# Running the mixer behind the tiles of both edge layers, two node tiles at a time

**Trace summary.** How to read it: one execution, slowest core, us unless ns; L and a number is a source line. 1 busy time by engine, 2 the same in 40 slices (tenths; PEclk the granted TensorE clock), 3 DMA queues, 4 the chain that set the end, 5 groups by cost and what they waited for, 6 DMA issues and landing times. The chain is left out here.

```text
span 2336.8 us, 30199 instructions
## 1 busy us (share of the span) xinstructions
PE 1636.0 (70%) x7854; PEld 1030.0 (44%) x7854; DVE 1439.7 (62%) x4226; ACT 673.4 (29%) x2135; POOL 990.0 (42%) x986
## 2 busy tenths in 40 slices
PE   1179788605777777674635888988987880699996
PEld 1068333203443444442422455655655550666654
DVE  8965999925777777777215556466555465532322
ACT  2246111004466456544310011112111110123332
POOL 0010000057777777740047777556555200045553
PEclk9999999856678667767655878888977975589998
DMA  2043001134444444440154545344434308223332
GB/s 73 0 141 109 26 30 42 35 116 122 124 123 125 141 123 125 141 60 3 38 175 135 172 131 142 102 118 131 124 95 120 47 2 277 59 46 59 53 56 30
DMA packets 116983, 220.46 MB, mean 94 GB/s; under 512 B 30830, under 2 KB 79580, under 8 KB 113628
## 3 DMA queue, kind: packets, MB, share of 16 engines
q0 software_dynamic: 51584, 125.44, 22.6%
q1 hardware_dynamic: 45814, 71.65, 9.2%
q10 hardware_dynamic: 19430, 21.51, 2.8%
HBM read 190.98 MB, written 28.47 MB: 94 GB/s over the span
## 5 line engine op out<-in xcount | busy, mean ns | idle before, releaser
L904 POOL DMA_INDIRECT rows_h<-table,src_col x840 | 832.7, 991 | 870.3 <-POOLq L123 509.8
L1192 PE MATMUL ps_o<-rows_h,to_dst 128*128 128x260 f32 (+1 forms) x1680 | 626.3, 495 | 153.8 <-DVE acc L1048 81.1
L1048 DVE TENSOR_TENSOR acc<-acc,ps_o 128x260 f32 (+1 forms) x840 | 355.2, 423 | 271.3 <-PE ps_o L1192 220.3
L1192 PEld LDWEIGHTS ps_o<-rows_h,to_dst 128*128 128x128 f32 x1680 | 345.1, 234 | 326.7 <-issue 189.2
L1098 ACT ACTIVATE rows_h<-rows_h 128x64 f32<-128x64 f32 x1260 | 301.7, 332 | 0.0
L1030 DVE TENSOR_SCALAR to_dst<-iota_row,dst_col,weight 128x128 f32<-128x128 f32 x420 | 142.9, 354 | 21.2 <-issue 14.8
L790 PE MATMUL ps_src<-upto 128*128 128x420 f16 x400 | 124.9, 343 | 38.1 <-DVE upto L513 5.1
L1811 POOL DMA_INDIRECT out<-y_out,into_i x56 | 88.2, 1575 | 110.7 <-DVE y_out L1952 93.9
L513 DVE TENSOR_SCALAR upto<-tile,order 128x420 f16<-128x420 f16 x400 | 129.9, 325 | 0.0
L1024 DVE TENSOR_SCALAR to_dst<-iota_row,dst_col 128x128 f32<-128x128 f32 x420 | 118.3, 294 | 18.3 <-issue 14.3
L511 DVE TENSOR_SCALAR upto<-iota,lo,src_mid 128x128 f16<-128x128 f16 x400 | 123.8, 310 | 0.0
(11 more groups left out here) (479 smaller groups left out, 2486.8 us busy)
## 6 DMA issues: line engine op xcount, KB each, us to landing
dst_b<-dst_row SPq DMA_DIRECT2D x24, 1120.0 KB, 6.5
rows_h<-table,src_col POOLq DMA_INDIRECT x840
cnt<-lo_row SPq DMA_DIRECT2D x20, 640.0 KB, 3.9
ffn_w<-in_L_ffn_W ACTq DMA_DIRECT2D x2, 4096.0 KB, 29.8
mix_xg<-xn_rows ACTq DMA_DIRECT2D x12, 514.0 KB, 4.2
table<-on_lo SPq DMA_DIRECT2D x25, 130.0 KB, 2.0
table<-tabrow SPq DMA_DIRECT2D x25, 129.0 KB, 2.3
xn_rows<-by_run SPq DMA_DIRECT2D x5, 642.5 KB, 4.6
```

Of the source, the lines that this page charges most:

```text
L904: pool.indirect_dma_start(rows[:, t % ROWS, :], None, table, bass.IndirectOffsetOnAxis(k["src_col"][:, t:t + 1], 0)).then_inc(gathered[t / ...
L1048: dve.tensor_tensor(at, at, ps_o[t % OUTS][:, 0:W], ALU.add).then_inc(S["added"], 1)
L1192: pe.matmul(ps_o[t % OUTS][:, 0:W], to_dst[:, t % RING, :], rows[:, t % ROWS, :], start=True, stop=True).then_inc(S["summed"], 1)
```

**Old kernel.**

| what | value |
|---|---|
| median of 3 runs | 2333.94 us (2331.91 to 2334.95) |
| the profiled execution | 2338.52 us, span 2336.8 us |
| TensorE matmuls busy | 1636.0 us, 70% of the span |
| VectorE busy | 1439.7 us, 62% |
| GpSimd busy | 990.0 us, 42% |
| ScalarE busy | 673.4 us, 29% |
| gathers of both layers, on GpSimd | 840, 832.7 us busy |
| totals of both layers, on TensorE | 1680 instructions (two a tile), 626.3 us busy |

**Computes.**

```python
def reference(x, src, dst, ...):
    xn = _layernorm(x)
    # gnn: two attention layers over the edges
    h = relu(layernorm(gat(xn, W1, heads=4, ch=64)))
    g = gat(h, W2, heads=1, ch=256)
    # gat: e = leaky_relu(es[src] + ed[dst]); softmax of e over the edges of one dst; sum of h[src] * alpha by dst
    # mixer: reads xn only
    t = layernorm(xn) @ Wx + bx                # 8 heads of 32
    q = softmax(t @ Wq, axis=-1); k = softmax(t @ Wk, axis=nodes); v = t @ Wv
    fx = (q @ (k.T @ v)) @ Wo + bo + xn
    m = gelu(layernorm(fx) @ W1 + b1) @ W2 + b2 + fx     # 256 -> 1024 -> 256
    x = x + g + m
    return x + top2_of_8_experts(layernorm(x))
```

**Modification.** The mixer object is made once, around both edge layers, and its slots are numbered through both (0 to 839). Its three PSUM banks (two `up`, one `dn`, where there were two) are held over both layers, so layer 1 has three output banks in place of four and joins its small banks; layer 2 has four in place of three. Layer 1 takes over the preparation schedule of layer 2. A group is two node tiles, 13 groups, one every 58 edge tiles from slot 76. The softmax setup waits for its own load only.

```diff
-GT = 4
+GT = 2
...
-        with ExitStack() as layer:
-            acc = alloc(layer)("acc1", [P, NT, C + HEADS1])
-            edge_layer(nc, a, 1, HEADS1, C + HEADS1, k, k["ed1"], acc, table1, alloc, sems, dst_row, side, mixed)
-            between_layers(nc, a, k, acc, alloc, sems, table2)
-        with ExitStack() as layer:
-            acc = alloc(layer)("acc2", [P, NT, C + 2])
-            edge_layer(nc, a, 2, 1, C + 2, k, k["ed2"], acc, table2, alloc, sems, dst_row, side, mixed)
-            experts(nc, a, k, acc, alloc, sems, mixed, out)
+        acc = alloc(top)("acc", [P, NT, C + HEADS1])
+        with ExitStack() as beside:
+            mixer = Mixer(nc, a, k, beside, alloc(beside), sems(beside), side, mixed)
+            edge_layer(nc, 1, HEADS1, C + HEADS1, k, k["ed1"], acc[:], table1, alloc, sems, dst_row, mixer)
+            between_layers(nc, a, k, acc[:], alloc, sems, table2)
+            edge_layer(nc, 2, 1, C + 2, k, k["ed2"], acc[:, :, 0:C + 2], table2, alloc, sems, dst_row, mixer)
+        experts(nc, a, k, acc[:, :, 0:C + 2], alloc, sems, mixed, out)
...
-        OUTS = 4 if wide else 3
+        OUTS = 3 if wide else 4
         ps_o = [pt(f"ps_o{y}") for y in range(OUTS)]
+        ps_run = pt("ps_run")
         if wide:
-            ps_x, ps_ed, ps_s, ps_m = pt("ps_x"), pt("ps_ed"), pt("ps_s"), pt("ps_m")
-            END_R, IN_L, IN_R, SCALE = 64, 128, 192, 256
-            at_x, at_find, at_ends, at_carry, at_most, at_scale = 1, 2, 3, 5, 7, 10
-            at_max, at_chain, at_join, at_logits, at_old = 2, 4, 6, 8, 9
-            mixer = None
+            ps_x = pt("ps_x")
+            ps_m, ps_ed, ps_s = ps_x, ps_run, ps_run[:, 3 * H * K:]
         else:
-            ps_run = pt("ps_run")
             ps_x, ps_ed, ps_m, ps_s = ps_run, ps_run[:, P:P + 3 * K], ps_run[:, P + 3 * K:P + 4 * K], ps_run[:, P + 4 * K:]
...
+        at_x, at_find, at_ends, at_carry, at_most, at_scale = 6, 1, 8, 10, 12, 15
+        at_max, at_chain, at_join, at_logits, at_old = 7, 9, 11, 13, 14
+        slot0 = (layer - 1) * TILES
...
-                        if mixer and i < K:
-                            mixer.dve_slot(dve, own, t)
+                        if i < K:
+                            mixer.dve_slot(dve, own, slot0 + t)
...
-                        if mixer:
-                            mixer.pe_slot(pe, c * K + i)
+                        mixer.pe_slot(pe, slot0 + c * K + i)
...
-    BEGIN, PITCH = 64, 50
+    BEGIN, PITCH = 76, 58
...
-        self.up, self.dn = (pt("ps_up0"), pt("ps_up1")), (pt("ps_dn0"), pt("ps_dn1"))
+        self.up, self.dn = (pt("ps_up0"), pt("ps_up1")), (pt("ps_dn"),)
...
         if t == 12:
-            dve.wait_ge(S["w_in"], 16 * self.loads)
+            dve.wait_ge(S["qk_in"], 16)
```

More of the change, by code:

```diff
@@ L828, in _, with edge_layer @@
                 last_.then_inc(S["wide_turned"], 1)
-def edge_layer(nc, a, layer, H, W, k, ed, acc, table, alloc, sems, dst_row, side, mixed):
+def edge_layer(nc, layer, H, W, k, ed, acc, table, alloc, sems, dst_row, mixer):
     with ExitStack() as st:
@@ L856, in pt @@
             return st.enter_context(nc.psum_tensor(f"{name}_{layer}", [P, 512], F32))
-        OUTS = 4 if wide else 3
+        OUTS = 3 if wide else 4
         ps_o = [pt(f"ps_o{y}") for y in range(OUTS)]
+        ps_run = pt("ps_run")
         if wide:
-            ps_x, ps_ed, ps_s, ps_m = pt("ps_x"), pt("ps_ed"), pt("ps_s"), pt("ps_m")
-            END_R, IN_L, IN_R, SCALE = 64, 128, 192, 256
-            at_x, at_find, at_ends, at_carry, at_most, at_scale = 1, 2, 3, 5, 7, 10
-            at_max, at_chain, at_join, at_logits, at_old = 2, 4, 6, 8, 9
-            mixer = None
+            ps_x = pt("ps_x")
+            ps_m, ps_ed, ps_s = ps_x, ps_run, ps_run[:, 3 * H * K:]
         else:
-            ps_run = pt("ps_run")
             ps_x, ps_ed, ps_m, ps_s = ps_run, ps_run[:, P:P + 3 * K], ps_run[:, P + 3 * K:P + 4 * K], ps_run[:, P + 4 * K:]
[L868 to L871, removed]
+        END_R, IN_L, IN_R, SCALE = K, 2 * K, 2 * K + H, 2 * K + 2 * H
+        at_x, at_find, at_ends, at_carry, at_most, at_scale = 6, 1, 8, 10, 12, 15
+        at_max, at_chain, at_join, at_logits, at_old = 7, 9, 11, 13, 14
+        slot0 = (layer - 1) * TILES
         names = ("sum_own", "acc_zero", "ed_split", "onehot_in", "edge_set", "ed_found", "ends_set", "x_turned", "ends_turned",
@@ L895, in _ @@
                     sp.dma_start(dst_b[:], dst_rows[c:c + 1, :].to_broadcast([P, K * P])).then_inc(dst_in, 16)
-                    if mixer and c == 0:
+                    if wide and c == 0:
                         mixer.sp_loads(sp)
@@ L910, in _ @@
                 link = own.link
-                dve.memset(acc[:], 0.0).then_inc(S["acc_zero"], 1)
+                dve.memset(acc, 0.0).then_inc(S["acc_zero"], 1)
                 own.did(dve.memset(carry[:, :, 0:1], -BIG))
@@ L968, in logits @@
                     dve.wait_ge(gathered[c % 2], 16 * K * (c // 2 + 1))
-                    if not wide:
-                        dve.wait_ge(S["most_turned"], c + 1)
+                    dve.wait_ge(S["most_turned"], c + 1)
                     link(dve.tensor_reduce(edv[:], ps_ed[:, 0:K * H * 3].rearrange("p (t h w) -> p t h w", h=H, w=3), AX.X, ALU.add))
@@ L1048, in add @@
                     dve.tensor_tensor(at, at, ps_o[t % OUTS][:, 0:W], ALU.add).then_inc(S["added"], 1)
-                if mixer:
+                if wide:
                     mixer.dve_start(dve)
@@ L1105, in _ @@
                             weigh(c + 1)
-                        if mixer:
-                            mixer.act_slot(act, c * K + i)
-                if mixer:
+                        mixer.act_slot(act, slot0 + c * K + i)
+                if not wide:
                     mixer.act_end(act)
@@ L1200, in _, with __init__, pt @@
                             prepare(c + 1, i - STEP)
-                        if mixer:
-                            mixer.pe_slot(pe, c * K + i)
+                        mixer.pe_slot(pe, slot0 + c * K + i)
 class Mixer:
-    BEGIN, PITCH = 64, 50
-    def __init__(self, nc, a, k, sb, s, pt, side, mixed):
+    BEGIN, PITCH = 76, 58
+    def __init__(self, nc, a, k, stack, sb, s, side, mixed):
+        def pt(name):
+            return stack.enter_context(nc.psum_tensor(name, [P, 512], F32))
         self.nc, self.a, self.k, self.side, self.mixed = nc, a, k, side, mixed
@@ L1228, in __init__ @@
         self.AT, self.kvr = sb("mix_AT", [P, CC, QK]), sb("mix_kvr", [QK, 1])
-        self.u, self.mask, self.A = (self.res[0:QK, x, 0:C] for x in range(3))
+        self.u, self.mask, self.A = self.res[0:QK, 0, 0:C], self.res[0:QK, 1, 0:C], self.fx[0:QK, 0, 0:C]
         self.halves, self.gap, self.mv = sb("mix_halves", [P, GT, 6]), sb("mix_gap", [P, GT]), sb("mix_mv", [P, GT, 2])
         self.std, self.rstd = sb("mix_std", [P, GT]), sb("mix_rstd", [P, GT])
-        self.up, self.dn = (pt("ps_up0"), pt("ps_up1")), (pt("ps_dn0"), pt("ps_dn1"))
-        names = ("zeroed", "w_in", "blk_in", "um_in", "valid", "kmax", "kmax_turned", "diag", "kmax_b", "less", "exp", "ek", "summed",
+        self.up, self.dn = (pt("ps_up0"), pt("ps_up1")), (pt("ps_dn"),)
+        names = ("zeroed", "qk_in", "own", "w_in", "blk_in", "um_in", "valid", "kmax", "kmax_turned", "diag", "kmax_b", "less", "exp", "ek", "summed",
                  "a", "a_turned", "at", "prod", "ko", "q_turned", "qT", "attn", "fx", "var", "std", "hn", "turned", "hnT", "up", "gelu", "down",
@@ L1238, in __init__ @@
         self.groups = [range(t, min(t + GT, NT)) for t in range(0, NT, GT)]
-        self.loads = 11
+        self.loads = 10
     def at(self, t):
@@ L1249, in chunks @@
             return w.rearrange("(c p) n -> p c n", p=P)
-        sp.dma_start(self.qk[:].rearrange("p t n -> p (t n)"), side["qk"]).then_inc(S["w_in"], 16)
+        sp.dma_start(self.qk[:].rearrange("p t n -> p (t n)"), side["qk"]).then_inc(S["qk_in"], 16)
         sp.dma_start(self.wx.rearrange("p c n -> p (c n)"), side["wx"]).then_inc(S["w_in"], 16)
@@ L1322, in dve_slot @@
             dve.sem_inc(S["ek"], 1)
-        if t == 45:
+        if t == 52:
             dve.wait_ge(S["summed"], len(self.groups))
@@ L1326, in dve_slot @@
             dve.tensor_scalar(self.A, self.dn[0][0:QK, 0:C], self.kvr[:, 0:1], None, ALU.mult).then_inc(S["a"], 1)
-        if t == 51:
+        if t == 58:
             dve.wait_ge(S["prod"], 1)
@@ L1393, in act_slot @@
         for g in range(2, len(self.groups)):
-            if t == 22 + 3 * g:
+            if t == 22 + 2 * g:
                 act.wait_ge(S["summed"], g - 1)
@@ L1399, in copy @@
             act.activation(dst, src, ACT.Copy).then_inc(S[name], 1)
-        if t == 46:
+        if t == 53:
             act.wait_ge(S["summed"], len(self.groups))
@@ L1403, in act_slot @@
             act.dma_start(self.mask, self.side["mask"]).then_inc(S["um_in"], 16)
-        for turn, when in enumerate((48, 54, 60)):
```

(25 more changed lines are left out.)

**Forecast.** The prediction took gathers to pace layer 1 and TensorE, carrying the whole mixer, layer 2. About 105 us gained in layer 2 less about 37 us paid in layer 1 gave 68 us less: 2266 us, range 2222 to 2308.

**After the run.** New time over old: 1.026, so slower.

The kernel takes 2394.37 us after the change (median of 4 runs, 2390.2 to 2398.44), against 2334.02 us before (4 runs, 2331.91 to 2334.95): a ratio of 1.026, 95% interval 1.0241 to 1.0279. It is 60 us slower.

What follows compares the result with a forecast made beforehand.

Steps and rivals of the forecast that it cites:

- The gain in layer 2: Layer 2, edge tiles: with about half the mixer out, 1.35 us a tile; gives about 105 us over 420 tiles.
- layer 1 is paced by the gathers, so it has room: Layer 1: GpSimd's 78 gathers per 100 us, gaps 0.3 us or less, set the pace; TensorE is 74% busy.
- charged layer 1 only 37 us: Layer 1 pays 1.35 for 1.28 us a tile, plus some 8 us for softmax setup: about 37 us more.
- 0.30: Mixer's TensorE time per edge tile: 0.70 us at four node tiles per 50 becomes 0.30 at two per 58.
- the three output banks: Layer 1: only three output banks are left, one reason it pays; no separate size given.
- The prediction's rival: Layer 1: messages stuck behind gelus, 1.65 us a tile, layer 2 at 1.45; ends near 2390 us; slower 0.07.
- half as wide a matmul at about half the time: Mixer matmuls: halving the node tiles per group should cost little, as half the width takes about half the time.

**Why the prediction was wrong.**

The prediction was 2266 us (2222 to 2308), faster; measured were 2394 us against 2334 before.

**The gain in layer 2 came out close, in part by luck.** The prediction said that taking about half of the mixer out of layer 2 gives about 105 us, which works out as 1.60 down to 1.35 us an edge tile. Between its first and last add layer 2 went from 687.1 to 585.4 us, 102 us less, 1.64 down to 1.39 us a tile: both ends were taken 0.04 us too low. In the three kernels whose layer 2 was left as it was, that layer took 682 to 684 us, so 97 us is as good a figure. That layer 2's fourth output bank has a part in it was not tested.

**The step that failed: layer 1 is paced by the gathers, so it has room.** The prediction read 78 gathers per 100 us and gaps of 0.3 us as GpSimd setting the pace, and charged layer 1 only 37 us. It grew by 163 us, from 539.0 to 701.9. The gathers were hardly ever what it waited for. In the trace of before they were 58, 54, 52 and 52 tiles ahead of the add at tiles 35, 100, 200 and 300. The first step of a preparation that reads gathered rows needs them 47 or 48 tiles ahead. In nine of the eleven preparations within the layer the last of these rows had been issued 3.8 to 6.8 us before, and TensorE had no wait; before the first of the eleven it was idle 8.2 us until rows came, and 2.2 us before the last are put down to them too. So the gathers were close behind as a limit, but the layer's own chain of steps ran no faster: 539 us for 419 tiles, as against 542 us for the gathers, and the margin grew over the layer. That chain is TensorE and VectorE working a few tiles apart at most: 0.7 us a tile in the free part of a run, up to 5 us a tile while the next run is prepared. TensorE's 26% of idle time was part of that chain. Of 105 us idle in 600 to 1000 us, 44 were waits for VectorE's adds and one-hots, and 44 stood before the lookups, where the trace shows no engine that was waited for. The amount of work was not the error. TensorE's busy time in layer 1 rose from 394 to 540 us, and it was 413 us with the late order (explained next) alone: the slots added 126 to 146 us, 0.30 to 0.35 us a tile, where the prediction had 0.30.

**The largest single cost was not in the sum at all: the order of the preparation.** To free three banks the change gives layer 1 the order in which layer 2 prepares a run (its maxima and weights). In this late order the five lookups, small matmuls that fetch the targets' terms, stand six tiles earlier, ahead of VectorE's scans. The prediction named the three output banks and passed over the order. In the kernel before with only that order put into layer 1, the mixer still in layer 2 alone, the time was 2401.55 us, 66 us more; with the output and small banks reduced as well it was 2401.28 us, the same. With the same late order but the five lookups placed beside VectorE's scans (steps 7 to 11 in place of 1 to 5) it was 2334.15 us, nothing lost. So this is shown: the lookups used to run while VectorE was busy with its own steps of the preparation, of which the scans alone take 2.6 us. In the late order they stand on five tiles where VectorE has only one-hots and adds to do. Those tiles take about 2.6 us each where most took 0.7, and from 600 to 1000 us VectorE's waits for totals rose from 42 to 86 us. Then VectorE scans, and TensorE waits for it. It is 73 us of layer 1's 163.

Why the change did not keep the old order is argued from the code: it puts the lookups' results into the same PSUM bank as the ends and carries that VectorE reads between them. The Trainium skill, "PSUM — Partial Sum Buffer", section "PSUM bank collisions raise a hardware error", has it that two engines must not touch one bank in the same 32 partitions at the same time, even at different columns, and that the hardware does not arbitrate. No run here shows such a collision; the old order on the joined banks was not tried.

**The mixer's own slots cost 90 us in layer 1, the remainder (701.9 us, against 612.4 with the change's order and banks but without the slots).** The prediction gave them, with everything else, 37. Two parts were measured on the kernel after the change. With ScalarE weighing the gathered rows (its messages) four tiles ahead of the mixer's slots the kernel took 2359.92 us, 34 less: this order of the messages is a third of the 90. The prediction's rival was that messages stand behind gelus that wait for TensorE, and it priced that at 2390 us. The price is near the measured time by luck: such waits exist, but of TensorE's 20.5 us of waits for messages in layer 1, 12.5 were at the last tile of a run, whose message stood behind the next run's weights, and no gelu. With half of the wide matmuls left out in layer 1 the kernel took 2373.09 us, 21 less for 35 us of TensorE's busy time. Both together took 2344.53 us, 50 less. About 40 us of the 90 remain with the other half of the matmuls, all of VectorE's mixer steps and whatever three output banks cost beside them; how they divide is open.

ScalarE also changes its function table 25 times inside layer 1 now, where it never did before, 1.28 us each, 32 us in all. The Trainium skill, "ScalarE: Activation LUTs", section "What ACT_TABLE_LOAD costs", gives 1283 ns for one load; the trace agrees with 1.28 us. Some of those loads lie in waits for TensorE, as the one at 703.79 us before a gelu that had 3.75 us more to wait, so their own price was not isolated.

**A smaller term:** the prediction took half as wide a matmul at about half the time. The up product's instructions, before and after, over the whole kernel:

```profile
L1543 PE MATMUL ps_up<-mix_hnT,mix_w x224: 271/592/1201, 1375.3 to 1924.0; 128*128 128x512 f32 x96, 128*128 128x128 f32 x16
```

```profile
L1537 PE MATMUL ps_up<-mix_hnT,mix_w x416: 271/379/796, 706.9 to 1971.8; 128*128 128x256 f32 x128, 128*128 128x128 f32 x11
```

The median is 379 ns for 592, 0.64 of the time, and the line's busy time rose from 105.0 to 124.0 us. No run isolates what these 19 us cost.

**Main cause:** layer 1 was no place with spare time. Freeing banks there cost 73 us by undoing an overlap of TensorE and VectorE, and the mixer's slots another 90 us, against 102 us gained in layer 2.

**What to carry to other kernels.**

A stage whose engines are 75% busy can still be full, if two of them take turns a few tiles apart: look at the time tile by tile before calling its idle time room, and count how far a producer runs ahead of what its consumer needs before calling it the one that sets the pace. When a change frees banks or buffers by taking another order of steps, price that order by itself on the kernel before; here it was 66 us, and on the kernel before one moved step number took it back. Steps of an in-order engine that wait for another engine (a gelu for its matmul, the next run's weights for VectorE) should stand behind work that a third engine needs next; here that gave 34 us.

**What the runs showed of the hardware.**

In the stretch of lookups of the late order TensorE was 10.33 of 13 us busy and ran at the lower clock level throughout, granted clock 0.50, 1.2 GHz; the two instructions of one total took 1.21 us there. At the higher level (granted clock 1.00 from 806.0 to 807.2 us in the kernel before) they took 0.68 us. The windows view of the kernel with the late order alone:

```profile
825.00:838.00 13.00, 10.33 (x46) 6.35 (x47) 3.66 (x12) 0.53 (x3) 9.95 (x11) 0.50 0.60 188
```

Over 600 to 1000 us the granted clock was 0.68 with the lookups on their own and 0.74 with them beside the scans. So the lost overlap and a lower clock came together, and part of the price may be paid through the clock; the two were not separated. An estimate from these rows for the totals alone: five of them beside the lookups at 0.53 us more make up to 2.7 us a run, of the 6.6 us (73 us over eleven preparations) that the late order cost.
